# Attention probabilities and one-hot offsets read by VectorE from PSUM in a graph kernel with indirect gathers

## The chip, the cores and the metric

One core of one Trainium2 chip. The time is that of one launch of the whole program in device microseconds: 7010.85 us, the median of three runs (7010.24 to 7012.68). L12 is line 12 of the kernel before.

## What is computed

A graph of 12500 nodes with 256 features and 212500 edges, sorted by target node. Two layers, each added to its input and normalised. Cut to what matters:

```python
# layer 0: attention over 8 heads of 32 features
h = einsum('ni,hio->hno', x, W)
edge_attn = leaky_relu(attn_src[:, src] + attn_dst[:, dst], 0.2)
e = exp(edge_attn - max(edge_attn))
out = segment_sum(e / (segment_sum(e, dst)[dst] + 1e-10) * h[:, src], dst) + x
x = layernorm(x + out)
# layer 1: two weighted sums over the edges, a root node's row, 256x256 products
h = segment_sum(w * (x @ W1)[src], dst) + b1
z = segment_sum(w * (leaky(concat(h, root1)) @ W2)[src], dst) + b2
x = layernorm(x + leaky(concat(leaky(z), root2) @ Wl + bl))
```

## The kernel before

The three sums over the edges are three **rounds** (r = 0, 1, 2), each over all edges in chunks of 128 (one edge on each partition). There are 1661 chunks, four to a group, three groups (12 chunks) to a block, two buffers of blocks ("slots"). The program is written by hand, one instruction stream for each engine, with semaphores; the order in each stream is the order of the code.

In each round GpSimd issues one indirect DMA for each chunk (L531): it fetches 128 rows of a table in HBM by the indices in the tile idx. Ahead of each group it waits until TensorE has summed the same group of the block two before (semaphore group_done, L528), which frees the buffer. TensorE sums a group (L874): the stationary operand is a one-hot matrix, 128 edges x 64 nodes of a window, the moving one the gathered rows, so the sum over edges is a matmul. ScalarE copies the sum out of PSUM (L612), TensorE turns it (L886, L889), and VectorE adds it into a window of the big accumulator in SBUF (L1182 and L1401).

**Round 0** scales each gathered row with its attention probability. When a block's rows have landed, VectorE makes the scores (L1200, L1202) and their maximum (L1205); TensorE turns the maxima (L902), VectorE takes the running maximum (L1210), TensorE spreads it (L909), ScalarE copies it (L638) and makes the probabilities (L640, into the gathered rows' own last 8 columns, from where they are summed too) and the factor that rescales the old sums (L642). VectorE, which has meanwhile built the next block's one-hot in bf16 (L1146), multiplies rows and probabilities, one instruction for each group (L1223). Here both inputs lie in the tile work, in SBUF. TensorE then sums groups 0 and 1; the last group's sum comes in the next block's turn, right behind L909.

**Rounds 1 and 2** have edge weights in place of probabilities. They go into the one-hot, built one block ahead by weighted_hot: L1146 compares offsets and the numbers 0 to 63, L1390 multiplies with the weights, both over 12 x 64 columns in SBUF. Beside the sums these rounds make the node products of finished windows, one batch of 91 nodes for each block: in round 1 TensorE multiplies sums with W1 (L990, into bank 0 or 1 by turns), ScalarE copies out (L751), VectorE takes the leaky maximum (L1408), TensorE multiplies with W2 (L1002), VectorE adds a row (L1418). Round 2 does its batch with L1408, L1002, L1418, L1479, L1482 and the normalisation. The last batches of a round follow behind the last block, two at a time.

Of the kernel before, what the change touches and what calls it, by code (L numbers as in the profile page):

```python
# [26 lines left out]
ALU = mybir.AluOpType  # L27
# [23 lines left out]
def build(nc, a, out):  # L51
# [149 lines left out]
    with ExitStack() as ctx:  # L201
# [56 lines left out]
        wide = [ctx.enter_context(nc.psum_tensor(f"wide{i}", [P, 1024], F32)) for i in range(4)]  # L258
        banks = [wide[i // 2][:, i % 2 * 512:(i % 2 + 1) * 512] for i in range(8)]

        def turned16(half):
            return banks[half][0:WINDOW, 0:GROUP * P // 2].bitcast(BF16)

# [111 lines left out]
        weights_in, root_in, root_x = sem("weights_in"), sem("root_in"), sem("root_x")  # L375
        root_step, root_mm, root_ok = sem("root_step"), sem("root_mm"), sem("root_ok")
        cleared = sem("cleared")
        p2_h, p2_act, p2_z, p2_row = sem("p2_h"), sem("p2_act"), sem("p2_z"), sem("p2_row")
        p2_out = [sem(f"p2_out{s}") for s in (0, 1)]
        p2_leaky, p3_in = sem("p2_leaky"), sem("p3_in")  # L380
# [185 lines left out]
        def _(act):  # L566
# [65 lines left out]
            def softmax(last, blk, nxt):  # L632
                if blk:
                    n, rows, s = sum(blk.sizes), blk.rows, blk.slot

                    act.wait_ge(max_wide, blk.b + 1)
                    act.sem_inc(waited, 1)
                    act.activation(neg_max[s][:, :], banks[5][:, 448:449], ACT.Copy).then_inc(neg_ready, 1)  # L638
                    act.wait_ge(neg_ready, blk.b + 1)
                    act.activation(gathered(s, TW)[0:rows, 0:n, D:D + H], leaky[0:rows, 0:n * H].rearrange("p (c h) -> p c h", h=H), ACT.Exp,  # L640
                                   bias=neg_max[s][0:rows, 0:1]).then_inc(prob_ready, 1)
                    act.activation(shrink[s][:, :], neg_max[1 - s][:, :], ACT.Exp, bias=neg_max[s][:, 0:1], scale=-1.0).then_inc(prob_ready, 1)  # L642
                    later_idx(0, blk, nxt)
                if last:
                    copy_group(0, last, len(last.sizes) - 1)
                for q in range(BLOCK_GROUPS):
                    if nxt and q < len(nxt.sizes):
                        copy_turned(nxt, q)
                    if blk and 0 < q < len(blk.sizes):
                        copy_group(0, blk, q - 1)  # L650
                if nxt:
                    copy_hot(nxt)
# [21 lines left out]
            def attend_plain():  # L674
                plain_copy(0, 0)()

                act.wait_ge(max_wide, 1)
                neg = neg_max[TAIL[-1].slot]
                act.activation(neg[:, :], banks[5][:, 448:449], ACT.Copy).then_inc(neg_ready, 1)
                act.wait_ge(neg_ready, 1)  # L680
                act.activation(heads[REC:REC + 1, :], heads[REC:REC + 1, :], ACT.Identity, bias=neg[REC:REC + 1, 0:1]).then_inc(neg_ready, 1)
                act.wait_ge(neg_ready, 2)
                plain_copy(1, 0)()
# [55 lines left out]
                    step(bt)  # L739
            over_batches_ahead(act, T1, copy_tile, finish_rows)  # L740

            act.wait_ge(weights_in, 16 * 9)


            def act_h(blk, bt):
                n = bt.rows
                act.wait_ge(p2_h, bt.b + 1)
                at_least(act, p2_z, bt.b - 1)
                act.sem_inc(waited, 1)
                for k in range(KB):  # L750
                    act.activation(h_t[bt.slot][:, k, 0:n], banks[bt.slot][:, k * P:k * P + n], ACT.Identity,  # L751
                                   bias=bias_cols[:, k:k + 1]).then_inc(p2_act, 1)


# [45 lines left out]
        def _(pe):  # L800
# [92 lines left out]
            def attend(last, blk, nxt):  # L893

                def sum_scaled(q):
                    if blk and q < len(blk.sizes) - 1:
                        pe.wait_ge(scaled, blk.group + q + 1)
                        sum_group(0, blk, q)
                if blk:
                    rows, s = blk.rows, blk.slot  # L900
                    pe.wait_ge(top_done, blk.b + 1)
                    pe.transpose(banks[5][0:1, 320:320 + rows], top[0:rows, 0:1], ident[0:rows, 0:rows]).then_inc(top_turned, 1)  # L902
                if last and len(last.sizes) > 1:
                    turn_group(0, last, len(last.sizes) - 2)
                if blk:
                    pe.wait_ge(max_run, blk.b + 1)
                    at_least(pe, neg_ready, blk.b)
                    pe.sem_inc(waited, 1)
                    pe.matmul(banks[5][:, 448:449], minus_ones[0:1, :], run_max[s][0:1, 0:1], start=True, stop=True).then_inc(max_wide, 1)  # L909
                if last:  # L910
                    q = len(last.sizes) - 1
                    pe.wait_ge(scaled, last.group + q + 1)
                    sum_group(0, last, q)
                ahead = len(nxt.sizes) if nxt else 0
                for q in range(min(2, ahead)):
                    turn_hot(nxt, q)
                if blk:
                    pe.wait_ge(R[0]["hot_ready"], blk.b + 1)
                sum_scaled(0)
                if ahead:  # L920
                    pick(nxt, 0)
                if ahead > 2:
                    turn_hot(nxt, 2)
                if last:
                    turn_group(0, last, len(last.sizes) - 1)
                for q in range(1, ahead):
                    pick(nxt, q)
                sum_scaled(1)
                for q in range(len(blk.sizes) - 2 if blk else 0):
                    turn_group(0, blk, q)  # L930
# [22 lines left out]

            def attend_plain():
                pe.wait_ge(top_done, 1)
                pe.transpose(banks[5][0:1, 320:320 + P], top[:, 0:1], ident[:, :]).then_inc(top_turned, 1)
                pe.wait_ge(max_run, 1)
                pe.matmul(banks[5][:, 448:449], minus_ones[0:1, :], run_max[0][0:1, 0:1], start=True, stop=True).then_inc(max_wide, 1)
                plain_turn(1, 0)()
            by_windows(pe, attend_windows, attend_plain)  # L960

# [21 lines left out]
            def mm_h(blk, bt):  # L983
                n, s = bt.rows, bt.slot
                pe.wait_ge(R[1]["added"], blk.group - 1 if blk else GROUPS)
                pe.sem_inc(waited, 1)
                at_least(pe, p2_act, 2 * (bt.b - 1))
                for f in range(KB):
                    for k in range(KB):
                        mm = pe.matmul(banks[s][:, f * P:f * P + n], W1s[:, k, f * P:(f + 1) * P],  # L990
                                       sums3[:, k, bass.ds(bt.n0, n)], start=(k == 0), stop=(k == KB - 1))
                mm.then_inc(p2_h, 1)

# [59 lines left out]
        def _(dve):  # L1053
# [114 lines left out]
            def add_group(blk, q):  # L1168
# [6 lines left out]
                new = banks[6 + half][:, 0:KB * WINDOW].rearrange("p (k j) -> p k j", k=KB)  # L1175
                hwin, hnew = heads[0:H, bass.ds(base, WINDOW)], banks[6 + half][0:H, KB * WINDOW:(KB + 1) * WINDOW]
                if q == 0:

                    dve.scalar_tensor_tensor(out=win, in0=win, scalar=shrink[s][:, 0:1], in1=new, op0=ALU.mult, op1=ALU.add)
                    dve.scalar_tensor_tensor(out=hwin, in0=hwin, scalar=shrink[s][0:H, 0:1], in1=hnew, op0=ALU.mult, op1=ALU.add)  # L1180
                else:
# [5 lines left out]
            def attend(last, blk, nxt):  # L1187
# [19 lines left out]
                    add_group(last, q)  # L1207
                if blk:
                    dve.wait_ge(top_turned, blk.b + 1)
                    dve.tensor_scalar(turned_top[0:1, 0:rows], banks[5][0:1, 320:320 + rows], run_max[1 - s][0:1, 0:1], LOWEST,  # L1210
                                      ALU.max, ALU.max, accum_out=run_max[s][0:1, 0:1]).then_inc(max_run, 1)
                if last and len(last.sizes) > 1:
                    add_group(last, len(last.sizes) - 2)
# [1 line left out]
                    hot16_rows(nxt)  # L1215
                if blk:

                    dve.wait_ge(prob_ready, blk.b * 2 + 2)
                    for q, size in enumerate(blk.sizes):
                        c0 = q * GROUP  # L1220
                        v = gathered(s, TW)[0:rows, c0:c0 + size, 0:D].rearrange("p c (h o) -> p c h o", h=H)
                        pr = gathered(s, TW)[0:rows, c0:c0 + size, D:D + H]
                        dve.tensor_tensor(v, v, pr.unsqueeze(3).broadcast_to((rows, size, H, HD)), ALU.mult).then_inc(scaled, 1)  # L1223
                if last:
                    add_group(last, len(last.sizes) - 1)
# [65 lines left out]
            def attend_plain():  # L1291
# [3 lines left out]
                over_chunks(dve, plain_peak)  # L1295
                dve.tensor_reduce(top[:, :], peak[:, :], AX_X, ALU.max).then_inc(top_done, 1)
                dve.wait_ge(top_turned, 1)
                dve.tensor_scalar(turned_top[0:1, :], banks[5][0:1, 320:320 + P], run_max[1][0:1, 0:1], LOWEST,
                                  ALU.max, ALU.max, accum_out=run_max[0][0:1, 0:1]).then_inc(max_run, 1)
                dve.wait_ge(neg_ready, 2)  # L1300
                plain_add(1, 0)()
# [76 lines left out]
            dve.wait_ge(root_mm, 1)  # L1378
            dve.tensor_copy(root1_row, banks[4][:, 0:D]).then_inc(root_ok, 1)
            dve.wait_ge(weights_in, 16 * 9)  # L1380

            def weighted_hot(r, blk):

                n, rows, s = sum(blk.sizes), blk.rows, blk.slot
                at_least(dve, R[r]["added"], (blk.b - 1) * BLOCK_GROUPS)
                dve.sem_inc(waited, 1)
                one_hot(r, blk, hot[s], hot_step)
                dve.wait_ge(hot_step, (r - 1) * NBLOCKS + blk.b + 1)
                h3 = hot[s][0:rows, 0:n * WINDOW].rearrange("p (c j) -> p c j", j=WINDOW)
                dve.tensor_tensor(h3, h3, w_now[0:rows, bass.ds(blk.chunk, n)].unsqueeze(2).broadcast_to((rows, n, WINDOW)),  # L1390
                                  ALU.mult).then_inc(R[r]["hot_ready"], 1)

            def add_weighted(r, blk, q):

# [112 lines left out]
```

## Time and profile before

| what | value |
|---|---|
| median of three runs | 7010.85 us |
| profiled execution, span | 7009.3 us |
| TensorE busy | 4590.5 us, 65% |
| VectorE busy | 2611.4 us, 37% |
| ScalarE busy | 1385.3 us, 20% |
| GpSimd busy | 5053.6 us, 72% |

PE is TensorE, PEld its weight loads, DVE VectorE, ACT ScalarE, POOL GpSimd. A gather's row is the time in which GpSimd works on its descriptors, not that of the transfer. "Idle before" is the engine's idle time ahead of an instruction, with what ended it; "issue" is time in which it waited for nothing that the profile shows.

### The profile page before, as it was taken

What the parts mean: (1) busy time and instruction counts of PE and PEld (TensorE: products, weight loads), DVE (VectorE), ACT (ScalarE), POOL (GpSimd) and SP (SyncE); (2) the same over time, 40 slices, a digit from 0 to 9 for tenths busy, and PEclk for the clock granted to TensorE, in tenths of its full rate; (3) what the DMA queues carried; (4) which work ended last, traced back from release to release, by engine and by line L of the source; (5) the groups of instructions that cost most, each with busy time, mean ns of one, the idle gap of its engine ahead of it and who ended that gap; (6) DMA issues with size and microseconds to landing.
All of it is one profiled execution on the core that took longest, in us unless ns stands there. A gap on an engine that the chain in (4) does not pass through costs nothing.

```text
span 7009.3 us, 90555 instructions
## 1 busy us (share of the span) xinstructions
PE 4590.5 (65%) x19770; PEld 2664.2 (38%) x19770; DVE 2611.4 (37%) x6123; ACT 1385.3 (20%) x3703; POOL 5053.6 (72%) x5001
## 2 busy tenths in 40 slices
PE   7466666666666665776766767676666666666665
PEld 5243433433433332444444434443333333333333
DVE  4444454444444465222222222223333333333333
ACT  1122222222222252111111111111111111111111
POOL 0777777777777724777777777776777777777776
PEclk9788888888888866778778877877777777777777
DMA  5333333333333334333333333333333333333333
GB/s 167 85 98 100 98 99 100 99 98 99 99 99 97 99 117 132 109 108 109 109 109 108 109 108 108 109 109 93 113 114 115 114 114 115 115 115 114 115 115 96
DMA packets 391353, 758.35 MB, mean 108 GB/s; under 512 B 137655, under 2 KB 231672, under 8 KB 391318
## 3 DMA queue, kind: packets, MB, share of 16 engines
q0 software_dynamic: 239136, 659.92, 33.0%
q10 hardware_dynamic: 70462, 52.75, 2.4%
q1 hardware_dynamic: 81720, 45.29, 2.3%
q8 instruction: 13, 0.21, 0.0%
q14 instruction: 22, 0.18, 0.0%
HBM read 704.52 MB, written 53.05 MB: 108 GB/s over the span
## 4 chain that ended last, share of the span: by engine, by line
PE 33%; POOL 27%; issue 20%; DMA 11%; DVE 6%; DVEq 2%; ACT 1%; ACTq 1%; POOLq 0%; SPq 0%
POOL work L531 27%; PE wide L874 27%; DMA work<-table,idx 10%; PE wide L1002 2%; PE wide L848 1%; DVEq L1153 1%; PE wide L886 1%; DMA table_dst<-work 1%; PE wide L909 1%; DVE sums L1443 1%; DVE hot L1146 1%; DVE hot L1390 1%; DVE turned_top L1210 0%; DVE score L1200 0%; DVE small L1308 0%
## 5 line engine op out<-in xcount | busy, mean ns | idle before, releaser
L531 POOL DMA_INDIRECT work<-table,idx x4983 | 5020.4, 1008 | 1763.7 <-issue 1640.5
L874 PE MATMUL wide<-work,hot 128*64 128x256 f32 (+1 forms) x9966 | 3259.3, 491 | 1261.1 <-DMA work<-table,idx 939.5
L874 PEld LDWEIGHTS wide<-work,hot 128*64 128x64 f32 x9966 | 1677.4, 178 | 2517.1 <-issue 1874.5
L612 ACT ACTIVATE group_sums<-wide 64x256 f32<-64x256 f32 (+1 forms) x1248 | 472.2, 378 | 2640.4 <-PE wide L874 2640.4
L1401 DVE TENSOR_TENSOR sums<-sums,wide 128x128 f32 x832 | 240.2, 289 | 1942.7 <-PE wide L886 1766.5
L886 PE MATMUL wide<-ident,group_sums 64*128 64x64 f32 x2496 | 417.2, 248 | 192.1 <-ACT group_sums L612 175.2
L1223 DVE TENSOR_TENSOR work<-work 128x1024 f32<-128x1024 f32 x416 | 484.2, 1218 | 3.5 <-ACT shrink L642 3.5
L886 PEld LDWEIGHTS wide<-ident,group_sums 64*128 64x128 f32 x2496 | 251.9, 140 | 527.5 <-issue 504.5
L1146 DVE TENSOR_TENSOR hot<-rel_cols,iota_f 128x768 f32<-128x768 f32 (+1 forms) x420 | 399.5, 951 | 103.3 <-DVE sums L1401 94.1
L1408 DVE SCALAR_TENSOR_TENSOR heads<-heads 128x182 f32<-128x182 f32 (+1 forms) x276 | 97.9, 355 | 729.1 <-ACT heads L751 435.4
L589 ACT ACTIVATE idx<-idx_cols 128x12 int32 (+1 forms) x420 | 86.6, 207 | 1420.1 <-DMA work<-table,idx 1397.3
L902 PE MATMUL wide<-ident,top 128*1 128x128 f32 x140 | 42.9, 307 | 494.7 <-DVE top L1205 494.7
L1002 PE MATMUL wide<-heads 128*91 128x256 f32 x1104 | 307.8, 402 | 9.4 <-DVE heads L1408 9.4
L1390 DVE TENSOR_TENSOR hot<-hot,heads 128x768 f32<-128x768 f32 x280 | 265.8, 949 | 32.7
L1200 DVE TENSOR_TENSOR score<-work,leaky 128x96 f32<-128x96 f32 (+1 forms) x140 | 36.0, 257 | 648.6 <-DMA work<-table,idx 648.4
L621 ACT ACTIVATE hotT<-wide 64x512 bf16<-64x512 bf16 x416 | 229.8, 585 | 28.2 <-PE wide L848 5.7
L1182 DVE TENSOR_TENSOR sums<-sums,wide 128x128 f32 x276 | 79.6, 288 | 393.0 <-PE wide L889 369.1
L902 PEld LDWEIGHTS wide<-ident,top 128*1 128x1 f32 x140 | 11.1, 79 | 520.4 <-DVE top L1205 520.3
L909 PE MATMUL wide<-run_max,minus_ones 1*128 1x1 f32 x280 | 74.6, 333 | 177.3 <-DVE turned_top L1210 177.3
L990 PE MATMUL wide<-sums,heads 128*128 (+2 forms) x1104 | 156.0, 285 | 52.3 <-issue 51.7
L1418 DVE TENSOR_TENSOR heads<-wide,heads 91x256 f32<-91x256 f32 (+1 forms) x276 | 116.1, 421 | 181.5 <-PE wide L1002 181.5
L848 PE MATMUL wide<-ident,hot 128*64 128x128 bf16 x1661 | 180.4, 260 | 3.5 <-DVE hot L1146 3.5
(126 smaller groups left out, 2877.2 us busy)
## 6 DMA issues: line engine op xcount, KB each, us to landing
work<-table,idx POOLq DMA_INDIRECT x4983
table<-work ACTq DMA_DIRECT2D x48, 264.0 KB, 2.3
heads<-table SPq DMA_DIRECT2D x137, 91.0 KB
table<-heads ACTq DMA_DIRECT2D x137, 91.0 KB
out<-heads ACTq DMA_DIRECT2D x137, 91.0 KB
work<-in_x SPq DMA_DIRECT2D x48, 256.0 KB, 2.6
work<-in_x SPq DMA_DIRECT2D x24, 512.0 KB, 3.4
table<-work ACTq DMA_DIRECT2D x24, 512.0 KB, 3.9
```

Of the source, the lines that this page charges most:

```text
L531: pool.indirect_dma_start(gathered(blk.slot, widths[r])[0:blk.rows, c, :], None, tables[r], bass.IndirectOffsetOnAxis(ap=idx[blk.slot][0:b ...
L612: act.activation(group_sums[half][:, 0:widths[r]], banks[2 + half][0:WINDOW, 0:widths[r]], ACT.Copy).then_inc(R[r]["group_copied"], 1)
L621: act.activation(hotT[half][:, 0:size * P].rearrange("p (c e) -> p c e", e=P)[:, :, 0:rows], turned16(half)[:, 0:size * P].rearrange("p (c ...
L848: mm = pe.transpose(turned16(half)[:, c * P:c * P + rows], hot16[0:rows, cc * WINDOW:(cc + 1) * WINDOW], ident16[0:rows, 0:rows])
L874: mm = pe.matmul(banks[2 + half][0:WINDOW, 0:widths[r]], hot[blk.slot][0:rows, c * WINDOW:(c + 1) * WINDOW], gathered(blk.slot, widths[r]) ...
L886: mm = pe.transpose(banks[6 + half][:, k * WINDOW:(k + 1) * WINDOW], group_sums[half][:, k * P:(k + 1) * P], ident[0:WINDOW, 0:WINDOW])
L990: mm = pe.matmul(banks[s][:, f * P:f * P + n], W1s[:, k, f * P:(f + 1) * P], sums3[:, k, bass.ds(bt.n0, n)], start=(k == 0), stop=(k == KB ...
L1002: mm = pe.matmul(banks[4 + s][0:n, 0:D], h_t[s][:, k, 0:n], w[:, k, :], start=(k == 0), stop=(k == KB - 1))
L1146: ins = dve.tensor_tensor(to[0:rows, 0:n * WINDOW].rearrange("p (c j) -> p c j", j=WINDOW), rel_cols[0:rows, bass.ds(blk.chunk, n)].unsque ...
L1223: dve.tensor_tensor(v, v, pr.unsqueeze(3).broadcast_to((rows, size, H, HD)), ALU.mult).then_inc(scaled, 1)
L1390: dve.tensor_tensor(h3, h3, w_now[0:rows, bass.ds(blk.chunk, n)].unsqueeze(2).broadcast_to((rows, n, WINDOW)), ALU.mult).then_inc(R[r]["ho ...
L1401: dve.tensor_tensor(win, win, new, ALU.add).then_inc(R[r]["added"], 1)
```

## The change

It leaves the data and the order of the rounds alone and moves two small inputs to PSUM.

- Round 0: ScalarE makes the probabilities twice, first into PSUM (12 x 8 columns in bank 4 or 5), then where they were. VectorE's product reads the PSUM copy and waits for it alone; TensorE's first group sum of a block waits for the second copy, and VectorE's rescaling addition for the shrink factor.
- Rounds 1 and 2: the one-hot is built chunk by chunk, 12 tensor_scalar instructions (equal to the offset, times the weight) of 64 columns each, which read the numbers 0 to 63 from bank 1 of PSUM and the offset and the weight as per-partition scalars from SBUF.
- Since bank 1 now holds those numbers, L990 writes bank 0 in each batch, and waits until ScalarE has read the batch before.
- The turned maxima and the spread maximum move within bank 5.

```diff
+        top_row = banks[5][0:1, 384:384 + P]
+        max_col = banks[5][:, 384:385]
+        iota_p = banks[1][:, 0:WINDOW]
+        prob_p = [banks[4 + s][:, 288:288 + BLOCK * H] for s in (0, 1)]
...
@@ ScalarE, softmax of round 0
                     act.wait_ge(neg_ready, blk.b + 1)
+                    act.activation(prob_p[s][0:rows, 0:n * H], leaky[0:rows, 0:n * H], ACT.Exp,
+                                   bias=neg_max[s][0:rows, 0:1]).then_inc(prob_ready, 1)
                     act.activation(gathered(s, TW)[0:rows, 0:n, D:D + H], ...
@@ ScalarE, between the first layer norm and round 1
+            act.activation(iota_p, iota_f[:, :], ACT.Copy).then_inc(iota_ok, 1)
@@ ScalarE, act_h
-                    act.activation(h_t[bt.slot][:, k, 0:n], banks[bt.slot][:, k * P:k * P + n], ACT.Identity,
+                    act.activation(h_t[bt.slot][:, k, 0:n], banks[0][:, k * P:k * P + n], ACT.Identity,
@@ TensorE, attend
                     pe.wait_ge(R[0]["hot_ready"], blk.b + 1)
+                    pe.wait_ge(prob_ready, blk.b * 3 + 2)
                 sum_scaled(0)
@@ TensorE, mm_h
-                at_least(pe, p2_act, 2 * (bt.b - 1))
+                at_least(pe, p2_act, 2 * bt.b)
...
-                        mm = pe.matmul(banks[s][:, f * P:f * P + n], W1s[:, k, f * P:(f + 1) * P],
+                        mm = pe.matmul(banks[0][:, f * P:f * P + n], W1s[:, k, f * P:(f + 1) * P],
@@ VectorE, add_group
                 if q == 0:
-
+                    dve.wait_ge(prob_ready, blk.b * 3 + 3)
@@ VectorE, attend
-                    dve.wait_ge(prob_ready, blk.b * 2 + 2)
+                    dve.wait_ge(prob_ready, blk.b * 3 + 1)
...
-                        pr = gathered(s, TW)[0:rows, c0:c0 + size, D:D + H]
+                        pr = prob_p[s][0:rows, c0 * H:(c0 + size) * H].rearrange("p (c h) -> p c h", h=H)
                         dve.tensor_tensor(v, v, pr.unsqueeze(3).broadcast_to((rows, size, H, HD)), ALU.mult).then_inc(scaled, 1)
@@ VectorE, weighted_hot of rounds 1 and 2
-                one_hot(r, blk, hot[s], hot_step)
-                dve.wait_ge(hot_step, (r - 1) * NBLOCKS + blk.b + 1)
-                h3 = hot[s][0:rows, 0:n * WINDOW].rearrange("p (c j) -> p c j", j=WINDOW)
-                dve.tensor_tensor(h3, h3, w_now[0:rows, bass.ds(blk.chunk, n)].unsqueeze(2).broadcast_to((rows, n, WINDOW)),
-                                  ALU.mult).then_inc(R[r]["hot_ready"], 1)
+                for c in range(n):
+                    last = dve.tensor_scalar(hot[s][0:rows, c * WINDOW:(c + 1) * WINDOW], iota_p[0:rows, :],
+                                             rel_cols[0:rows, bass.ds(blk.chunk + c, 1)], w_now[0:rows, bass.ds(blk.chunk + c, 1)],
+                                             ALU.is_equal, ALU.mult)
+                last.then_inc(R[r]["hot_ready"], 1)
```

## Rows read from the trace of the kernel before

**Rows 1.** The page: the span, and the costliest group of instructions.

```profile
span 7009.3 us, 90555 instructions
...
L531 POOL DMA_INDIRECT work<-table,idx x4983 | 5020.4, 1008 | 1763.7 <-issue 1640.5
```

**Rows 2.** Stretches, L531 alone: us, busy (x), clock, DMA share, GB/s.

```profile
213.90:2507.10 2293.20, 1779.72 (x1661) 0.81 0.37 99
2696.90:4822.80 2125.90, 1618.83 (x1661) 0.79 0.37 108
4847.30:6976.10 2128.80, 1621.84 (x1661) 0.77 0.39 114
```

**Rows 3.** Line L531, each round: min/median/max ns, first and last start.

```profile
L531 POOL DMA_INDIRECT work<-table,idx x1661: 902/949/2006, 214.0 to 2506.1; - x185
...
L531 POOL DMA_INDIRECT work<-table,idx x1661: 889/947/1735, 2696.9 to 4821.9; - x185
...
L531 POOL DMA_INDIRECT work<-table,idx x1661: 887/948/1727, 4847.4 to 6975.2; - x185
```

**Rows 4.** Timeline of round 0: start us, us, engine, line, [idle before].

```profile
1007.39 0.26 DVE L1200 TENSOR_TENSOR score<-work,leaky 128x96 f32<-128x96 f32 x1 [4.23 <-DMA work<-table,idx]
...
1010.68 3.78 PE L874 MATMUL wide<-work,hot 128*64 128x264 f32 x8
...
1010.88 0.96 DVE L1146 TENSOR_TENSOR hot<-rel_cols,iota_f 128x768 bf16<-128x768 f32 x1
...
1011.07 0.38 ACT L640 ACTIVATE work<-leaky,neg_max 128x96 f32<-128x96 f32 x1
...
1011.76 3.49 DVE L1223 TENSOR_TENSOR work<-work 128x1024 f32<-128x1024 f32 x3
...
1012.05 1.75 POOL L531 DMA_INDIRECT work<-table,idx  x1 [0.30 <-issue]
...
1014.10 1.97 POOL L531 DMA_INDIRECT work<-table,idx  x1 [0.30 <-issue]
...
1017.62 0.94 POOL L531 DMA_INDIRECT work<-table,idx  x1 [0.30 <-PE wide L874]
...
1021.40 0.22 PE L889 MATMUL wide<-ident,group_sums 64*8 64x64 f32 x1
...
1024.28 0.26 DVE L1200 TENSOR_TENSOR score<-work,leaky 128x96 f32<-128x96 f32 x1 [4.62 <-DMA work<-table,idx]
```

**Rows 5.** Timeline of round 1: gathers that start under a VectorE operation.

```profile
2787.30 0.96 DVE L1390 TENSOR_TENSOR hot<-hot,heads 128x768 f32<-128x768 f32 x1
2787.38 1.70 POOL L531 DMA_INDIRECT work<-table,idx  x1 [0.30 <-issue]
...
2858.62 0.42 DVE L1418 TENSOR_TENSOR heads<-wide,heads 91x256 f32<-91x256 f32 x1 [0.64 <-PE wide L1002]
2858.82 0.94 POOL L531 DMA_INDIRECT work<-table,idx  x1 [0.30 <-issue]
```

**Rows 6.** Lines by form, round 0, VectorE: xcount | busy us, mean ns.

```profile
L1183 DVE TENSOR_TENSOR heads<-heads,wide 8x64 f32 x274 | 55.3, 202 | 0.0
...
L1180 DVE SCALAR_TENSOR_TENSOR heads<-heads,shrink,wide 8x64 f32 x137 | 36.0, 263 | 0.0
```

**Rows 7.** Lines by form, round 2, VectorE, the same columns.

```profile
L1482 DVE TENSOR_TENSOR heads<-heads 91x256 f32<-91x256 f32 x133 | 56.0, 421 | 10.8
```

**Rows 8.** Timeline of round 1, one block.

```profile
4015.38 0.96 DVE L1146 TENSOR_TENSOR hot<-rel_cols,iota_f 128x768 f32<-128x768 f32 x1 [0.26 <-DVE sums L1401]
...
4016.46 0.96 DVE L1390 TENSOR_TENSOR hot<-hot,heads 128x768 f32<-128x768 f32 x1
...
4019.91 0.35 DVE L1408 SCALAR_TENSOR_TENSOR heads<-heads 128x182 f32<-128x182 f32 x1 [2.49 <-ACT heads L751]
...
4024.82 1.10 PE L1002 MATMUL wide<-heads 128*91 128x256 f32 x4
```

**Rows 9.** Timeline of the tail of round 1.

```profile
4832.26 3.69 PE L990 MATMUL wide<-sums,heads 128*128 128x91 f32 x16 [0.57 <-DVE sums L1401]
```

More of the change, by code:

```diff
@@ L377, in build @@
         cleared = sem("cleared")
+        iota_ok = sem("iota_ok")
         p2_h, p2_act, p2_z, p2_row = sem("p2_h"), sem("p2_act"), sem("p2_z"), sem("p2_row")
@@ L637, in softmax @@
                     act.sem_inc(waited, 1)
-                    act.activation(neg_max[s][:, :], banks[5][:, 448:449], ACT.Copy).then_inc(neg_ready, 1)
+                    act.activation(neg_max[s][:, :], max_col, ACT.Copy).then_inc(neg_ready, 1)
                     act.wait_ge(neg_ready, blk.b + 1)
+                    act.activation(prob_p[s][0:rows, 0:n * H], leaky[0:rows, 0:n * H], ACT.Exp,
+                                   bias=neg_max[s][0:rows, 0:1]).then_inc(prob_ready, 1)
                     act.activation(gathered(s, TW)[0:rows, 0:n, D:D + H], leaky[0:rows, 0:n * H].rearrange("p (c h) -> p c h", h=H), ACT.Exp,
@@ L678, in attend_plain @@
                 neg = neg_max[TAIL[-1].slot]
-                act.activation(neg[:, :], banks[5][:, 448:449], ACT.Copy).then_inc(neg_ready, 1)
+                act.activation(neg[:, :], max_col, ACT.Copy).then_inc(neg_ready, 1)
                 act.wait_ge(neg_ready, 1)
@@ L901, in attend @@
                     pe.wait_ge(top_done, blk.b + 1)
-                    pe.transpose(banks[5][0:1, 320:320 + rows], top[0:rows, 0:1], ident[0:rows, 0:rows]).then_inc(top_turned, 1)
+                    pe.transpose(top_row[:, 0:rows], top[0:rows, 0:1], ident[0:rows, 0:rows]).then_inc(top_turned, 1)
                 if last and len(last.sizes) > 1:
@@ L908, in attend @@
                     pe.sem_inc(waited, 1)
-                    pe.matmul(banks[5][:, 448:449], minus_ones[0:1, :], run_max[s][0:1, 0:1], start=True, stop=True).then_inc(max_wide, 1)
+                    pe.matmul(max_col, minus_ones[0:1, :], run_max[s][0:1, 0:1], start=True, stop=True).then_inc(max_wide, 1)
                 if last:
@@ L955, in attend_plain @@
                 pe.wait_ge(top_done, 1)
-                pe.transpose(banks[5][0:1, 320:320 + P], top[:, 0:1], ident[:, :]).then_inc(top_turned, 1)
+                pe.transpose(top_row, top[:, 0:1], ident[:, :]).then_inc(top_turned, 1)
                 pe.wait_ge(max_run, 1)
-                pe.matmul(banks[5][:, 448:449], minus_ones[0:1, :], run_max[0][0:1, 0:1], start=True, stop=True).then_inc(max_wide, 1)
+                pe.matmul(max_col, minus_ones[0:1, :], run_max[0][0:1, 0:1], start=True, stop=True).then_inc(max_wide, 1)
                 plain_turn(1, 0)()
@@ L1209, in attend @@
                     dve.wait_ge(top_turned, blk.b + 1)
-                    dve.tensor_scalar(turned_top[0:1, 0:rows], banks[5][0:1, 320:320 + rows], run_max[1 - s][0:1, 0:1], LOWEST,
+                    dve.tensor_scalar(turned_top[0:1, 0:rows], top_row[:, 0:rows], run_max[1 - s][0:1, 0:1], LOWEST,
                                       ALU.max, ALU.max, accum_out=run_max[s][0:1, 0:1]).then_inc(max_run, 1)
@@ L1297, in attend_plain @@
                 dve.wait_ge(top_turned, 1)
-                dve.tensor_scalar(turned_top[0:1, :], banks[5][0:1, 320:320 + P], run_max[1][0:1, 0:1], LOWEST,
+                dve.tensor_scalar(turned_top[0:1, :], top_row, run_max[1][0:1, 0:1], LOWEST,
                                   ALU.max, ALU.max, accum_out=run_max[0][0:1, 0:1]).then_inc(max_run, 1)
@@ L1380, in _ @@
             dve.wait_ge(weights_in, 16 * 9)
+            dve.wait_ge(iota_ok, 1)
             def weighted_hot(r, blk):
```

## The prediction

> **What bounds the kernel now.** I read the page first for the line that fills the span, then the three gather rounds as separate stretches, then one block of a round in order of time.
>
> The page gives GpSimd's indirect gather, L531, 5020.4 us of a 7009.3 us span in 4983 pieces, and most of its idle time is "issue", not a wait [rows 1]. The reader is to see 4983 = 3 x 1661: one gather for each chunk of 128 edges in each of the three rounds. Split by round, the gathers take 2293.2, 2125.9 and 2128.8 us [rows 2]; all else (tables, first layer norm, tails) is about 460 us. The median gather is 0.949, 0.947 and 0.948 us, but the longest is 2.006, 1.735 and 1.727 us [rows 3]. With a gap of 0.30 us between two gathers [rows 4, 5] a block of 12 needs 15.0 us, and a round of 1661 some 2080 us. So GpSimd runs from gather to gather in all three rounds, and what makes a round longer than 2080 us is mostly that some gathers are stretched. The sums: 1779.7 - 1661 x 0.949 = 203.4 us in round 0, 1618.8 - 1661 x 0.947 = 45.8 in round 1, 1621.8 - 1661 x 0.948 = 47.2 in round 2; together 296.4 us [rows 2, 3].
>
> The timeline says what stretches them. In round 0 VectorE's three products L1223 run from 1011.76 to 1015.25; the gather that starts at 1012.05 takes 1.75 us, and the one at 1014.10 takes 1.97 and ends at 1016.07, 0.82 us after the last product [rows 4]. In round 1, L1390 runs from 2787.30 to 2788.26, and the gather that starts at 2787.38 ends at 2789.08, again 0.82 us after it. An ordinary gather ends 0.95 us after its start: it seems to need something at about 0.13 us that the VectorE operation holds to its end. Both operations read two tensors in SBUF. The pair that decides is in the same rows: L1418 reads one tensor in PSUM and one in SBUF, runs from 2858.62 to 2859.04, so through 0.13 us of the gather that starts at 2858.82, and this one takes 0.94 us [rows 5]. Reading one of the two from PSUM leaves the gather alone.
>
> **The change part by part.**
>
> Round 0, the product. L1223 keeps its size and its place, but its second input moves to PSUM. By the contrast above its stretches go: 1.82 us in the block shown (0.80 + 1.02) [rows 4], fewer in others, since 139 blocks at 1.82 would be 253 us and the sum is 203.4. The two-input operations left in the round are the short L1200 and L1202 and the one-hot L1146 (1010.88 to 1011.84): it ends 0.21 us before the next gather starts [rows 4]. It would have to move 0.34 us later to reach the 0.13 us point. Its place hangs on the landing of the rows, which hangs on GpSimd, so I keep it where it is. Gain 203 us.
>
> Does the product itself get slower? A VectorE operation of 256 columns takes 0.421 us with both inputs in SBUF (L1482) [rows 7] and 0.42 with one in PSUM (L1418) [rows 5]. I take no change; the upper bound, a read at half rate, would make the three products some 3.5 us longer, VectorE is free of them from 1015.25 to the next landing at 1024.28 [rows 4], and the bound still costs nothing. The Trainium skill speaks against the PSUM operand here: "VectorE: DVE Perf Modes", the errata section, charges a PSUM source 62 cycles more of fixed cost than an SBUF source. By it each product would be about 65 ns longer (an estimate from that page). The sum would be the same, as VectorE isn't the limit; rows 5 and 7 show no such difference.
>
> Round 0, ScalarE. One more exponential, 0.38 us (L640) [rows 4], in front of the old one, so the old exponential, the shrink factor and the copy of the next indices come about 0.4 us later. VectorE waits now for the first exponential alone, ready at 1011.45; it was held by its own one-hot to 1011.84, so nothing moves. TensorE's new wait is before the first group sum, which needs a product (1011.76 + 1.2) anyway. The shrink's new wait stands ahead of an addition in the next block. The indices are for a block two ahead. Cost 0; the cover is one product on VectorE. If it weren't there, 0.4 us x 139 = 56 us would be the price.
>
> Rounds 1 and 2, the one-hot. Two operations of 0.96 us on two SBUF tensors (L1146, L1390) become 12 of 64 columns, with the numbers 0 to 63 from PSUM and two per-partition scalars. The nearest row is L1180: 64 columns, PSUM in, one pointer scalar, 263 ns; without a pointer scalar (L1183) 202 ns [rows 6]. Neighbours start about as far apart. Low end 0.20, value taken 0.27, high end 0.39 (0.26 plus the 0.12 us that lies between L1390 and the one before it where addresses are worked out). That is 2.4, 3.2 or 4.7 us for a block against 2.0 now. Is it hidden? The one-hot of the next block is built now up to 4017.42, and VectorE then waits for L1408 at 4019.91, which feeds TensorE's L1002 only at 4024.82 [rows 8]. At 3.2 us it ends near 4018.6, at 4.7 near 4020.1, and L1002 doesn't notice. Its own user comes a whole block later. Cost 0. The stretches of both rounds, 93.0 us, go, except what L1408, L1479 and L1482 (two SBUF inputs, 0.35 to 0.42 us) cause: few of them meet a gather's start. Lowest 0; highest (0.42 - 0.13) us x 277 blocks = 80 us if one met a gather every time; I take 5 us, near the low end: a block of these rounds loses 0.33 us now (45.8 / 139), one stretch under L1390 as in rows 5 is 0.75 us, so the one-hot alone can account for the loss, and the short operations keep their places behind the landing.
>
> The single bank for the hidden product (L990): within the round TensorE writes it once a block and ScalarE has read it long before. In the tail of round 1 two batches come one behind the other: their 16 matmuls take 3.69 us [rows 9], and the second half has now to wait for ScalarE's copies of the first (two of 0.36 us at most, as a copy of 96 columns (L640) takes 0.38, and the hand-overs), twice: 1 us each, +2 us, between 0 and 4. The copy of the 64 numbers to PSUM, once, hides behind the load of the weights.
>
> Sum: 7009.3 - 203.4 - 93.0 + 5 + 2 = 6719.9 us for the profiled execution. The median of the runs (7010.85) stands 1.6 us above its span, so 6721; I say 6720.
>
> **What becomes late next.** In round 0 a gather with index 8 of a block needs the buffer that TensorE's last group sum frees. That sum ended at 1010.68 + 3.78 = 1014.46, and the gather started at 1017.62 [rows 4]; without stretches it would start at 1015.80, so 1.3 us of slack are left. TensorE's own round: it ends at 1021.62 for a landing at 1007.39, 14.2 us, against a new period of 15.0. Both hold, but narrowly, and those matmuls run at 0.81 mean granted clock [rows 2], between the two levels of 1.2 and 2.4 GHz.
>
> **The rivals.**
>
> *TensorE takes over round 0.* For: the slacks of 1.3 and 0.8 us. Against: its work per block is unchanged, and in the block shown the last sum already runs slowly (3.78 us for eight matmuls). If its work per block grew by 1.3 us, 0.5 us a block would be lost: 139 x 0.5 = 70 us, 6790. Chance 0.07.
>
> *The PSUM operand frees only half.* The new tensor_scalar form (pointer scalars in SBUF) still stretches gathers: 6720 + 93 = 6813; or the long product does, since rows 5 show it for a 0.42 us operation only: 6720 + 203 = 6923. Chance 0.05 together. *It frees nothing:* 7009 + 2 = 7011, no change. Chance 0.02, as it asks that the contrast in rows 5 be luck.
>
> *Slower: the chain of 12 becomes the bound of rounds 1 and 2.* Place: VectorE, in front of L1408. From the chain's start at 4015.38, L1408 has to be done by 4024.82, so 12 x t + 0.35 may take 9.4 us: the point is t = 0.76 us. Above it a block grows by 12 x (t - 0.76); at t = 1.0, with address work on VectorE's queue for 24 moving scalars, by 2.9 us, x 277 = 800 us: some 7520. Slower than before, so a loss of over 290 us or 1.05 us a block, from t = 0.85. The rows put t at 0.20 to 0.39. Chance 0.03.
>
> **How the numbers follow.** Forecast 0.83, TensorE 0.07, half 0.05, nothing 0.02, slower 0.03. A run can be told from no change at about 0.2%, 14 us. Faster: 0.83 + 0.07 + 0.05 = 0.95. The low end is the forecast with every stretch gone and somewhat shorter gaps, 6703; the high end takes the TensorE case in, 6790, which also covers most of the 80 us bound on the short operations.
>
> **What would show it.** Right: L531's median stays at 0.95 and its mean falls to it in all rounds; L1223's successor stays at 1.22 us and no gather over 1 us begins under it; rounds of about 2085 us; the twelve operations 2.4 to 4.7 us in sum. Wrong: gathers of 1.7 to 2 us under the product or the chain; idle time before L531 put down to TensorE's group sums; L1408 or L1002 waiting on the chain.

## The result, and the profile after

The changed kernel takes 6731.7 us (median of 4 runs, 6719.6 to 6734.9) against 7011.8 us: ratio 0.9597, 95% interval 0.9586 to 0.9609, so 4.0% faster. The profiled execution took 6719.6 us with a span of 6717.0. The forecast was 6720, range 6703 to 6790.

The gathers' line (L537 here, L531 before) by round, with the columns of [rows 2] and [rows 3]:

```profile
214.40:2304.70 2090.30, 1577.78 (x1661) 0.84 0.41 108
2498.30:4576.40 2078.10, 1571.45 (x1661) 0.81 0.38 111
4603.10:6684.80 2081.70, 1575.02 (x1661) 0.77 0.40 117
```

```profile
L537 POOL DMA_INDIRECT work<-table,idx x1661: 898/946/1683, 214.4 to 2303.7; - x185
...
L537 POOL DMA_INDIRECT work<-table,idx x1661: 884/946/1131, 2498.3 to 4575.5; - x185
...
L537 POOL DMA_INDIRECT work<-table,idx x1661: 891/946/1196, 4603.1 to 6683.9; - x185
```

Round 0 lost 202.9 us, round 1 47.8, round 2 47.1, together 297.8. All other stretches of the program grew by 5.5 us: 7009.3 - 297.8 + 5.5 = 6717.0. Of the 5.5, 3.8 lie between the start of the last gather of round 0 and the first of round 1 (190.8 us before, 194.6 now), and 2.1 between the same two of rounds 1 and 2 (25.5 before, 27.6 now).

What went are mostly the long gathers, but not they alone. By the prediction's own sum (busy time less 1661 medians) the stretches are now 6.5, 0.1 and 3.7 us, after 203.4, 45.8 and 47.2: 286 us less. The medians are 0.003, 0.001 and 0.002 us lower, which is 10 us over 4983 gathers, and the gaps between them are some 1.5 us shorter.

The rule "ends 0.82 us after a VectorE operation with two SBUF inputs" holds for nearly every long gather. Before, 465 gathers take over 1.0 us, and 464 of them end 0.81 to 0.83 us after the end of such an operation; after, it is 101 of 102. The one left over is, in both, the first gather of round 0.

One block of round 0 in order of time, to set beside [rows 4]:

```profile
1003.00 0.34 ACT L646 ACTIVATE wide<-leaky,neg_max 128x96 f32<-128x96 f32 x1
1003.01 0.96 DVE L1156 TENSOR_TENSOR hot<-rel_cols,iota_f 128x768 bf16<-128x768 f32 x1
1003.28 0.36 ACT L648 ACTIVATE work<-leaky,neg_max 128x96 f32<-128x96 f32 x1
...
1003.89 3.48 DVE L1233 TENSOR_TENSOR work<-work,wide 128x1024 f32<-128x1024 f32 x3
1003.99 0.94 POOL L537 DMA_INDIRECT work<-table,idx  x1 [0.30 <-issue]
...
1005.23 0.94 POOL L537 DMA_INDIRECT work<-table,idx  x1 [0.30 <-issue]
...
1006.48 0.95 POOL L537 DMA_INDIRECT work<-table,idx  x1 [0.31 <-issue]
```

Three gathers start under the products, now L1233, and each takes 0.94 or 0.95 us where two took 1.75 and 1.97. The products last as long as before (3.48 us). The new exponential (L646, to PSUM) takes 0.34 us and ends before the one-hot does.

One block of round 1, to set beside [rows 8]:

```profile
4011.78 3.11 DVE L1399 TENSOR_SCALAR hot<-wide,rel_cols,heads 128x64 f32<-128x64 f32 x12 [0.46 <-DVE sums L1412]
4012.11 0.94 POOL L537 DMA_INDIRECT work<-table,idx  x1 [0.30 <-issue]
4013.35 0.94 POOL L537 DMA_INDIRECT work<-table,idx  x1 [0.30 <-issue]
4014.60 0.94 POOL L537 DMA_INDIRECT work<-table,idx  x1 [0.30 <-issue]
...
4017.23 0.35 DVE L1419 SCALAR_TENSOR_TENSOR heads<-heads 128x182 f32<-128x182 f32 x1 [2.34 <-ACT heads L760]
```

The chain of twelve takes 3.11 us and no gather under it is stretched. It ends at 4014.89; VectorE then still waits 2.34 us for ScalarE before L1419.

### The profile page after: what moved, and what is told of

Read it like the earlier page. It is cut to its first block, busy times and chain, and to the rows that moved or that the text cites. A ratio compares the mean times of both kernels' runs of the same rounds, so it can differ in the third digit from the quotient of the medians.

```text
span 6717.0 us, 95802 instructions
## 1 busy us (share of the span) xinstructions
PE 4523.7 (67%) x19770; PEld 2630.3 (39%) x19770; DVE 2938.3 (44%) x8885; ACT 1421.6 (21%) x3844; POOL 4757.5 (71%) x5001
## 4 chain that ended last, share of the span: by engine, by line
PE 30%; POOL 28%; issue 21%; DMA 10%; DVE 8%; DVEq 2%; ACT 1%; ACTq 1%; POOLq 0%; SPq 0%
POOL work L537 28%; PE wide L883 24%; DMA work<-table,idx 9%; DVE hot L1399 2%; PE wide L1012 2%; DVEq L1163 1%; PE wide L895 1%; PE wide L857 1%; DMA table_dst<-work 1%; DMA table<-work 1%; PE wide L918 1%; DVE sums L1454 1%; DVE turned_top L1220 0%; DVE score L1210 0%; DVE leaky L1212 0%
## 5 line engine op out<-in xcount | busy, mean ns | idle before, releaser
L537 POOL DMA_INDIRECT work<-table,idx x4983 | 4724.2, 948 | 1767.8 <-issue 1654.3
L883 PE MATMUL wide<-work,hot 128*64 128x256 f32 (+1 forms) x9966 | 3205.8, 485 | 1177.0 <-DMA work<-table,idx 749.0
L883 PEld LDWEIGHTS wide<-work,hot 128*64 128x64 f32 x9966 | 1652.3, 175 | 2408.6 <-issue 1670.2
L1399 DVE TENSOR_SCALAR hot<-wide,rel_cols,heads 128x64 f32<-128x64 f32 x3322 | 862.7, 335 | 107.1 <-DVE sums L1412 103.9
L1233 DVE TENSOR_TENSOR work<-work,wide 128x1024 f32<-128x1024 f32 x416 | 481.3, 1212 | 2.4 <-ACT wide L646 2.4
L1419 DVE SCALAR_TENSOR_TENSOR heads<-heads 128x182 f32<-128x182 f32 (+1 forms) x276 | 97.6, 354 | 353.0 <-ACT heads L760 252.6
L1000 PE MATMUL wide<-sums,heads 128*128 (+2 forms) x1104 | 157.2, 286 | 52.9 <-issue 50.7
L857 PE MATMUL wide<-ident,hot 128*64 128x128 bf16 x1661 | 184.1, 264 | 3.5 <-DVE hot L1156 3.5
L857 PEld LDWEIGHTS wide<-ident,hot 128*64 128x64 bf16 x1661 | 154.3, 141 | 66.0 <-issue 56.9
L1012 PEld LDWEIGHTS wide<-heads 128*91 128x91 f32 x1104 | 154.8, 160 | 62.3 <-issue 12.0
```

The source lines that it names most:

```text
L537: pool.indirect_dma_start(gathered(blk.slot, widths[r])[0:blk.rows, c, :], None, tables[r], bass.IndirectOffsetOnAxis(ap=idx[blk.slot][0:b ...
L857: mm = pe.transpose(turned16(half)[:, c * P:c * P + rows], hot16[0:rows, cc * WINDOW:(cc + 1) * WINDOW], ident16[0:rows, 0:rows])
L883: mm = pe.matmul(banks[2 + half][0:WINDOW, 0:widths[r]], hot[blk.slot][0:rows, c * WINDOW:(c + 1) * WINDOW], gathered(blk.slot, widths[r]) ...
L1000: mm = pe.matmul(banks[0][:, f * P:f * P + n], W1s[:, k, f * P:(f + 1) * P], sums3[:, k, bass.ds(bt.n0, n)], start=(k == 0), stop=(k == KB ...
L1012: mm = pe.matmul(banks[4 + s][0:n, 0:D], h_t[s][:, k, 0:n], w[:, k, :], start=(k == 0), stop=(k == KB - 1))
L1399: last = dve.tensor_scalar(hot[s][0:rows, c * WINDOW:(c + 1) * WINDOW], iota_p[0:rows, :], rel_cols[0:rows, bass.ds(blk.chunk + c, 1)], w_ ...
```

## The experiments

All are edits of the changed kernel. Each was timed against the kernel before on its own chip.

**Once more, unedited.**

> The changed kernel once more, unedited, to set the edits of it against on the same chip. 6715 to 6735 us; the spread of its runs (6719.6 to 6734.9 so far) is wider than that of the kernel before (7010.2 to 7013.6).

6731.6 us (6727.9 to 6735.0), ratio 0.9594 (0.9581 to 0.9607). Its profiled execution has round 0 at 2095.3 us, with more gather time and no more stretch:

```profile
L537 POOL DMA_INDIRECT work<-table,idx x1652: 945/949/1627, 214.0 to 2289.4; - x184
```

The median gather is 0.949 us here and 0.946 in the 6719.6 us execution. 0.003 us x 4983 = 15 us, where the two spans lie 12.2 us apart: the pace of the gathers itself differs from one execution to another. Only one execution of each run has a trace, so that this is the whole spread of the runs is likely, but not shown.

**One part at a time.** Product from PSUM with the old one-hot, put back as it was in the kernel before:

```diff
-                for c in range(n):
-                    last = dve.tensor_scalar(hot[s][0:rows, ...], iota_p[0:rows, :], ..., ALU.is_equal, ALU.mult)
-                last.then_inc(R[r]["hot_ready"], 1)
+                one_hot(r, blk, hot[s], hot_step)
+                dve.wait_ge(hot_step, (r - 1) * NBLOCKS + blk.b + 1)
+                dve.tensor_tensor(h3, h3, w_now[...], ALU.mult).then_inc(R[r]["hot_ready"], 1)
```

> The changed kernel with the old one-hot of rounds 1 and 2 (two operations of 0.96 us on SBUF tensors). Theory (a VectorE operation with two tensor inputs in SBUF holds back a gather that starts under it, and the two parts add up): round 0 stays near 2090 us, rounds 1 and 2 get their 93 us back, total about 6732 + 93 = 6825 us. Rival (only the sum of the load on VectorE counts, so that one part alone already brings nearly all): under 6760 us. Rival (the product from PSUM frees nothing): about 7010 us.

6813.4 us (6806.2 to 6814.4), ratio 0.9716 (0.9700 to 0.9733). Rounds 1 and 2 are back at the times of before, round 0 isn't:

```profile
213.20:2305.00 2091.80, 1578.41 (x1661) 0.84 0.41 108
2497.20:4624.50 2127.30, 1620.39 (x1661) 0.79 0.38 108
4650.30:6778.60 2128.30, 1621.60 (x1661) 0.77 0.40 114
```

And the new one-hot with the product reading SBUF:

```diff
-                    dve.wait_ge(prob_ready, blk.b * 3 + 1)
+                    dve.wait_ge(prob_ready, blk.b * 3 + 2)
-                        pr = prob_p[s][0:rows, c0 * H:(c0 + size) * H].rearrange("p (c h) -> p c h", h=H)
+                        pr = gathered(s, TW)[0:rows, c0:c0 + size, D:D + H]
```

> The changed kernel, but VectorE's product reads the probabilities in SBUF (the rows' last 8 columns) and waits for these. Theory: round 0 gets its 203 us back, gathers of 1.7 to 2 us under the product; about 6732 + 203 = 6935 us. Rival (one part alone brings nearly all): under 6800 us.

6918.9 us (6917.5 to 6921.9), ratio 0.9870 (0.9854 to 0.9887); round 0 takes 2293.2 us again. The spans of the two part kernels, 6811.1 and 6916.9, lie 94.1 and 199.9 us over the changed kernel's 6717.0, near the 93.0 and 203.4 of the sum: the parts add up. The run times are 12 and 16 us under what was expected; that was counted from 6732, and both profiled executions have gathers of 0.946 us.

**PSUM, or only another tile and a shorter wait?**

```diff
-        prob_p = [banks[4 + s][:, 288:288 + BLOCK * H] for s in (0, 1)]
+        prob_p = [sb(f"prob{s}", [P, BLOCK * H]) for s in (0, 1)]
```

> The changed kernel with its order and waits as they are, but the probabilities for the product in a small SBUF tile of their own in place of PSUM. Theory (what counts is that the second input is in SBUF at all): stretches as before, about 6935 us. Rival (it was the shorter wait, or that both inputs lay in the same tile): as the changed kernel, about 6732 us.

6915.7 us (6914.0 to 6919.2), ratio 0.9866 (0.9850 to 0.9882). Order, waits and tiles are those of the changed kernel; one input lies in SBUF, and the stretches are back:

```profile
1011.23 3.49 DVE L1233 TENSOR_TENSOR work<-work,prob 128x1024 f32<-128x1024 f32 x3
1011.35 1.92 POOL L537 DMA_INDIRECT work<-table,idx  x1 [0.30 <-issue]
1013.57 1.97 POOL L537 DMA_INDIRECT work<-table,idx  x1 [0.30 <-PE wide L883]
```

The second gather ends at 1015.54, 0.82 us after the products' end at 1014.72, as in [rows 4] and [rows 5]. So what counts for a two-tensor operation is that both inputs are in SBUF.

**Does the chain need PSUM?**

```diff
-  dve.tensor_scalar(hot[s][...], iota_p[0:rows, :], ...
+  dve.tensor_scalar(hot[s][...], iota_f[0:rows, :], ...
```

> The changed kernel, the numbers 0 to 63 of the chain read from SBUF in place of PSUM, so one tensor input and two per-partition scalars, all in SBUF. Theory as it stands (two tensor inputs hold back a gather, one does not): about 6732 us, no gather over 1.0 us under the chain. Rival, a rule of the Trainium skill (VectorE: DVE Perf Modes and SBUF - State Buffer: a single-source fp32 operation from SBUF to SBUF runs in a mode that takes both ports and locks GpSimd out): each gather that starts under one of the twelve waits for its end, up to 0.2 us for two or three gathers of a block, 30 to 110 us in 277 blocks, so 6760 to 6840 us, and the twelve become shorter.

6721.9 us (6721.6 to 6723.2), ratio 0.9589 (0.9573 to 0.9605): the same as the changed kernel. The longest gather between 2600 and 4570 us is 1.122 us; with PSUM it is 1.131:

```profile
L537 POOL DMA_INDIRECT work<-table,idx x1574: 942/946/1122, 2599.4 to 4569.4; - x197
```

What brought rounds 1 and 2 their 94 us is therefore the step from two tensor inputs to one tensor and two per-partition scalars, and not the copy of the 64 numbers in PSUM. That the twelve operations are short isn't enough by itself: an operation of 0.42 us with two SBUF inputs (L1490, L1479 before) still stretches gathers of round 2 in the changed kernel. It ends at 4732.35, and the gather under it at 4733.17, 0.82 us later:

```profile
4731.93 0.42 DVE L1490 SCALAR_TENSOR_TENSOR heads<-heads 91x256 f32<-91x256 f32 x1
4732.12 1.05 POOL L537 DMA_INDIRECT work<-table,idx  x1 [0.30 <-issue]
```

Twelve short operations with two tensor inputs each were not run.

The rule of the Trainium skill stands in the expectation above. Its price for the gathers, 30 to 110 us, didn't come: rounds 1 and 2 take 2080.8 and 2084.2 us, some 5 more in sum than in the profile after, at the same median gather, and under the chain the longest gather takes 1.02 us (0.96 with the numbers in PSUM). The other thing that it said, that the twelve become shorter, does show, in the rows of the chain, first with the numbers in SBUF, then in the changed kernel (min/median/max ns):

```profile
L1399 DVE TENSOR_SCALAR hot<-iota_f,rel_cols,heads x3322: 297/308/572, 2503.9 to 6692.9; 128x64 f32<-128x64 f32 x196
```

```profile
L1399 DVE TENSOR_SCALAR hot<-wide,rel_cols,heads x3322: 328/334/346, 2504.4 to 6690.9; 128x64 f32<-128x64 f32 x196
```

From SBUF the median operation is 26 ns shorter, but some take up to 572 ns; from PSUM none takes over 346. The long ones are a gather's doing: of the 3322 operations, 360 take over 400 ns, and all of them start 0.39 to 0.57 us after the start of a gather and end 0.01 to 0.03 us after its end. So here it is the gather that holds VectorE.

**Round 0's one-hot from PSUM too.**

```diff
+        iota_q = banks[1][:, 384:384 + WINDOW]
...
-                    iota_f[0:rows, :].unsqueeze(1).broadcast_to((rows, n, WINDOW)), ALU.is_equal)
+                    iota_q[0:rows, :].unsqueeze(1).broadcast_to((rows, n, WINDOW)), ALU.is_equal)
```

> The changed kernel, round 0's one-hot too reads the numbers 0 to 63 from PSUM (a second copy in bank 1, columns 384 on), still one operation of 768 columns. Theory (this one-hot now starts late enough in some blocks to run into a gather's start: 7.8 us of stretch in the profiled run, more in the runs that took 6732): no stretch of round 0 is left, 8 to 15 us faster than the changed kernel on the same chip, and the spread of the runs shrinks. Rival (the spread has another cause, such as the transfers between the rounds): 8 us at most in round 0, and the spread stays.

6723.3 us (6707.5 to 6727.6), ratio 0.9585 (0.9572 to 0.9598), 8.4 us under the changed kernel on the same chip, though the intervals overlap. The longest gather of round 0 was 1.68 us in one profiled execution of the changed kernel and 1.63 in the other; it is 1.14 now:

```profile
L538 POOL DMA_INDIRECT work<-table,idx x1660: 940/946/1137, 212.9 to 2286.2; - x185
```

Round 0 takes 2082.8 us, 7.5 us less than in the profile after, at the same median gather. The other half of the theory falls: the spread of the runs (20 us) didn't shrink.

**Both, and two banks again.** As the one before, with the chain's numbers from SBUF and L1000 (L990 before) in banks 0 and 1 by turns:

```diff
-                at_least(pe, p2_act, 2 * bt.b)
+                at_least(pe, p2_act, 2 * (bt.b - 1))
-                        mm = pe.matmul(banks[0][:, f * P:f * P + n], ...
+                        mm = pe.matmul(banks[s][:, f * P:f * P + n], ...
```

> As the one before, and the chain of twelve reads its numbers from SBUF, so that bank 1 is free again and the hidden product L1000 takes banks 0 and 1 by turns as in the kernel before. Theory: 2 us less in the tail of round 1 and nothing else, 6712 to 6720 us where the changed kernel has 6722 to 6732. Rival (the single bank costs nothing): as the one before it.

6725.6 us (6724.0 to 6730.6), ratio 0.9588 (0.9575 to 0.9601): the expected 6712 to 6720 was missed, and the time is that of the one before, in an execution with gathers of 0.949 us. The tail is where the two banks show:

```profile
L538 POOL DMA_INDIRECT work<-table,idx x1661: 887/949/1125, 2489.5 to 4574.2; - x185
...
L538 POOL DMA_INDIRECT work<-table,idx x1661: 892/949/1200, 4598.3 to 6687.8; - x185
```

From the last gather of round 1 to the first of round 2 it is 24.1 us; with one bank 27.6, in the profile after and in the experiment before. The bank is only a part of that. Here are TensorE's products of the tail in the changed kernel, and then the first of them in the kernel that differs from it by the chain's numbers in SBUF alone:

```profile
4585.49 1.99 PE L1000 MATMUL wide<-sums,heads 128*128 128x91 f32 x8 [0.57 <-DVE sums L1412]
...
4588.24 2.01 PE L1000 MATMUL wide<-sums,heads 128*128 128x91 f32 x8 [0.76 <-ACT heads L760]
```

```profile
4587.52 1.10 PE L1000 MATMUL wide<-sums,heads 128*128 128x91 f32 x8 [0.57 <-DVE sums L1412]
```

The wait for ScalarE's copies is 0.76 us, twice in the tail. The rest goes with TensorE's speed: the granted clock is 0.69 from 4585.4 to 4603.5 in the changed kernel, and 0.89 from 4587.4 to 4602.8 in the other, which has one bank as well and needs 25.3 us. With two banks and 24.1 us it is 0.88.

**How far the chain is hidden.** It was issued twice, then four times, the first times into spare tiles:

```diff
+        more = [[take(BLOCK * WINDOW) for _ in range(1)] for s in (0, 1)]     # range(3) for four times
-                for c in range(n):
-                    last = dve.tensor_scalar(hot[s][0:rows, ...
+                for to, c in [(to, c) for to in more[s] + [hot[s]] for c in range(n)]:
+                    last = dve.tensor_scalar(to[0:rows, ...
```

> The changed kernel with the chain of rounds 1 and 2 issued twice (the first time into a spare tile that nothing reads), 24 operations or 6.1 us at 0.252 us each in place of 3.1. Theory (the chain hides up to 9.4 us in front of L1419): within 5 us of the changed kernel. Rival (VectorE's order is already a limit: L1419, the leaky maximum, waits for the chain, and TensorE's product L1012 for that): each of 277 blocks 1.5 to 3 us longer, 7150 to 7550 us.

6743.2 us (6739.8 to 6744.0), ratio 0.9610 (0.9596 to 0.9625): 11.5 us over the changed kernel on the same chip, more than the 5 expected and far from the rival. At 6.1 us the chain is hidden but for these 11.5 us. Some 7 of them are stretches: the leaky maximum (L1420 here), which has two SBUF inputs, comes later and now meets the start of 49 gathers that take over 1.0 us, after 14. Another 4 are waits ahead of gathers in round 1.

> The changed kernel with the chain of rounds 1 and 2 issued four times (three times into spare tiles), 48 operations or 12.1 us. The point worked out ahead is 9.4 us for chain and L1419 together. Theory: 12.1 + 0.35 - 9.4 = 3.0 us more in each of 277 blocks, some 7560 us, and TensorE's product L1012 and the gathers wait. Rival (the blocks overlap enough for VectorE to be the limit only when it is full, here at 12.1 + 1.7 us of other work, under 15.0): within 30 us of the changed kernel.

8161.3 us (8160.1 to 8164.5), ratio 1.1648 (1.1629 to 1.1668). The sign and the place are the theory's, the size isn't: 1430 us over the changed kernel, 5.2 us a block, not 3.0. The waits of the profile, total, times and longest:

```profile
PE wide L1013 <- DVE heads L1420: 2430.2, 270, 10.1
...
POOL work L538 <- PE wide L884: 1580.6, 485, 17.2
```

and one turn of the loop:

```profile
4007.11 9.16 DVE L1400 TENSOR_SCALAR heads<-wide,rel_cols,heads 128x64 f32<-128x64 f32 x36 [0.46 <-DVE sums L1413]
...
4016.20 3.10 DVE L1400 TENSOR_SCALAR hot<-wide,rel_cols,heads 128x64 f32<-128x64 f32 x12
...
4019.22 0.33 DVE L1420 SCALAR_TENSOR_TENSOR heads<-heads 128x182 f32<-128x182 f32 x1
...
4019.79 1.99 PE L1013 MATMUL wide<-heads 128*91 128x256 f32 x4 [8.29 <-DVE heads L1420]
...
4021.71 3.09 PE L884 MATMUL wide<-work,hot 128*64 128x256 f32 x8
...
4026.18 0.29 DVE L1413 TENSOR_TENSOR sums<-sums,wide 128x128 f32 x1 [0.69 <-PE wide L896]
...
4026.74 9.17 DVE L1400 TENSOR_SCALAR heads<-wide,rel_cols,heads 128x64 f32<-128x64 f32 x36 [0.27 <-DVE sums L1413]
```

19.6 us from chain to chain: 12.2 for the chain and 7.4 from its end to the next. That is 4.6 over a block's 15.0 in this turn. From the chain's start to L1013 it is 12.7 us in place of 9.4, which is 3.2 more, near what was priced. The other 1.4 come behind it: from L1013 to the next chain it takes 7.0 us, where 15.0 - 9.4 leaves 5.6. With a hidden chain those four matmuls take 1.10 us [rows 8], at a granted clock of 1.00 (4024.8 to 4025.9 us), the upper level of 2.4 GHz; here TensorE has waited for 8 us, and they take 1.99 at 0.50 (4019.7 to 4021.8 us), the lower level of 1.2 GHz.

**How much slack TensorE has in round 0.** Its turns of the one-hot were issued twice and four times, into the same place:

```diff
-                for c in range(blk.sizes[q]):
+                for c in [c for _ in range(2) for c in range(blk.sizes[q])]:     # range(4) for four times
```

> The changed kernel, TensorE turns each one-hot of round 0 twice into the same place: 12 more transposes, about 1.2 us more of TensorE a block. Theory (TensorE ends 13.6 us after a landing on the mean and is wanted again at 15.9, so 2.3 us are free, and its last sum ends 1.3 us or more before the gather that needs the buffer): within 10 us of the changed kernel. Rival (round 0 is already at TensorE's limit): 0.4 to 1.2 us more in 139 blocks, 6790 to 6900 us.

6717.4 us (6715.5 to 6719.8), ratio 0.9586 (0.9570 to 0.9602).

> As the one before with each one-hot turned four times: 36 more transposes, about 3.7 us a block. Theory: 1.4 us over the 2.3 that are free, in 139 blocks, about 195 us: 6925 us; gathers of round 0 with index 0, 4 or 8 wait for TensorE's group sum. Rival (the slack is wider, since the two buffers of blocks let one block's delay run out in the next): within 30 us of the changed kernel.

6716.5 us (6713.3 to 6721.2), ratio 0.9586 (0.9570 to 0.9602). The expected 6925 for the second was missed: it is the same as the changed kernel both times, with 4983 more turns in the second, and round 0's gathers keep their pace (216.3 to 2306.1 us, against 214.4 to 2303.7):

```profile
L537 POOL DMA_INDIRECT work<-table,idx x1661: 894/946/1676, 216.3 to 2306.1; - x185
```

But the load put on was much smaller than the 3.7 us a block that I had priced. Round 0 (216 to 2306 us) and its turns L857, first in the changed kernel, then with each turn made four times:

```profile
216.00:2306.00 2090.00, 1466.99 (x8267) 878.31 (x8267) 1106.47 (x2617) 635.87 (x1655) 1576.50 (x1660) 0.84 0.41 108
...
L857 PE MATMUL wide<-ident,hot 128*64 128x128 bf16 x1652 | 182.9, 264 | 0.3 <-DVE hot L1156 0.3
```

```profile
216.00:2306.00 2090.00, 1638.21 (x13244) 1102.85 (x13244) 1108.89 (x2611) 655.67 (x1655) 1576.28 (x1660) 0.89 0.41 108
...
L857 PE MATMUL wide<-ident,hot 128*64 128x128 bf16 x6640 | 449.9, 228 | 3.5 <-DVE hot L1156 3.5
```

The turns take 267 us more, 1.9 us a block, but TensorE's busy time (the first number behind the comma) grows by 171 us alone, 1.2 us a block: the granted clock is 0.89 after 0.84, and the matmuls of the group sums (L883) take 437 ns on the mean after 470. So the second run shows that round 0 bears 1.2 us more a block at no loss, and says nothing of more; where TensorE's limit is stays open.

## Why the prediction was right

- **What bounds it.** L531 gathers stretched by VectorE operations with both inputs in SBUF, 296.4 us in all. The three rounds lost 297.8, of which 286 are stretches; with the 5 us that were to stay, the forecast had 291. The other 12 are the pace of the gathers and their gaps, which the forecast held fixed.
- **Round 0's product**, 203 us: the round lost 202.9, by 197 us less of stretches and about 6 of pace and gaps. The probabilities from an SBUF tile of their own undo it; moving the input to PSUM is the cause.
- **The product isn't slower in PSUM**: 3.48 us after 3.49. The 62 cycles more that the Trainium skill ("VectorE: DVE Perf Modes", errata section) gives a PSUM source don't show here.
- **Round 0's one-hot** was left at its place, with 0.34 us in hand. Here the forecast was wrong in part: it didn't keep its place in every block. Of round 0's gathers over 1.0 us, 59 now end 0.82 us after the one-hot, where 7 did before. The experiment that took this away won 7.5 us in round 0, a small term missing from the sum.
- **The chain** was priced at 3.2 us, measured 3.11 (0.334 us each by its row, but one starts before the other has ended, so 0.26 each), and hidden as argued.
- **The stretches of rounds 1 and 2**, 93.0 us less 5 that stay: about 4 stay (0.1 + 3.7), under the short operations with two SBUF inputs, and the two rounds lost 94.9, of which 5 are pace. The forecast put this on the reading of the 64 numbers from PSUM as much as on the single tensor input; the run with these numbers in SBUF shows that the second alone does it.
- **The single bank**, +2 us: the tail grew by 2.1, but the match is partly chance. The waits that were priced at 1 us each are 0.76 each, 1.5 together; the rest goes with the granted clock in the tail. The 3.8 us between rounds 0 and 1 were not in the sum; a repeat of the changed kernel has 191.1 us there, near the 190.8 of before, so they aren't shown to be the change's.
- **The rivals.** TensorE as the bound of round 0: no time lost in the changed kernel, nor with 1.2 us more of matmuls in each block. By the prediction's 0.8 us of slack 0.4 us a block would have gone, so that slack was set too small. Half or nothing freed: refuted by the gathers under product and chain. The slower case was real as a mechanism, but its point was probably put too late: 0.76 us for each operation came from 9.4 us between the chain's start and L1002, with TensorE as fast as before. With the 7.4 us around the chain of the run that made it four times, a period of 15.0 is full at 0.63 us; this is an estimate, as no run lies between 0.51 us (the chain made twice) and 1.02 (four times).
- **The run time.** The profiled execution (6719.6) met 6720 to 0.4 us, which is luck: 5 us less of stretches went than forecast and the rest of the program grew by 3.5 us more, while the faster pace and the shorter gaps brought 12. The median of the runs is 12 us higher. The profiled execution of the repeat, at 6731.8, has gathers of 0.949 us and not 0.946; for the other runs near it there is no trace.

## What to carry to other kernels

Where GpSimd issues indirect DMAs back to back, look at the longest of them beside the median, and at what VectorE was doing when a long one started; the price of a VectorE operation with two SBUF tensors isn't its own time but the stretch it puts on them. Moving one small input to PSUM, or turning a tensor input into a per-partition scalar, takes it away, even where VectorE then works longer (2938 us busy after 2611 before). For work that is now hidden, measure the loop that it sits in with the waiting engine at its slow rate, not at its fast one.

## What the runs showed of the hardware

- A gather needs VectorE out of the way at one moment near its start, about 0.13 us in: 565 of the 567 gathers over 1.0 us in the two traces end 0.81 to 0.83 us after the end of a VectorE operation with two SBUF inputs, and without one a gather takes 0.95. One VectorE input in PSUM is enough to spare it.
- The other way round, a gather can hold a VectorE operation with a single SBUF tensor input and SBUF output: 572 ns at most against a median of 308. Those over 400 ns all start 0.39 to 0.57 us into a gather, and end with it. With the input in PSUM none takes over 346 ns.
- The pace of the gathers differs between executions by 0.003 us on 0.946, which is 15 us in this kernel and more than most of the small edits here.
- More work can make TensorE's other work faster: with 267 us more of turns in round 0 the granted clock was 0.89 after 0.84, and 36% of the added time came back in the other matmuls.
